# Moving the bias add of the second pass from VectorE to Pool

**Profiler page.** How to read it: one execution, slowest core, us unless ns; L and a number is a source line. 1 busy time by engine, 2 the same in 40 slices (tenths; PEclk the granted TensorE clock), 3 DMA queues, 4 the chain that set the end, 5 groups by cost and what they waited for, 6 DMA issues and landing times.

```text
span 364.0 us, 5566 instructions
## 1 busy us (share of the span) xinstructions
PE 345.1 (95%) x2070; PEld 221.3 (61%) x2070; DVE 271.0 (74%) x290; ACT 138.1 (38%) x128; POOL 40.5 (11%) x145
## 2 busy tenths in 40 slices
PE   0999999799998979999999999999999999999996
PEld 0999999799998963444444444444444444444443
DVE  0288887579865675778778788787787787887875
ACT  1355555355554523323323323333233233233330
POOL 2222222168322200000000000000000000000000
PEclk9999999899999998999999999999999999999999
DMA  8999999999999310999999999999999999999995
GB/s 309 384 320 417 417 415 415 415 417 414 421 412 335 116 53 8 299 351 377 340 366 370 342 395 322 406 336 388 365 375 337 384 321 301 314 294 303 320 294 226
DMA packets 33861, 121.89 MB, mean 335 GB/s; under 512 B 3762, under 2 KB 4019, under 8 KB 33843
## 3 DMA queue, kind: packets, MB, share of 16 engines
q1 hardware_dynamic: 33696, 121.13, 91.9%
q10 hardware_dynamic: 146, 0.52, 0.4%
HBM read 79.69 MB, written 41.94 MB: 334 GB/s over the span
## 4 chain that ended last, share of the span: by engine, by line
PE 88%; DMA 7%; DVE 2%; issue 1%; ACT 1%; SPq 0%; POOLq 0%; ACTq 0%; POOL 0%
PE ps_o L325 61%; PE ps_y L309 26%; DMA slots<-in_ffn_wt 4%; DMA y_dram<-slots 2%; DMA slots<-in_cond_w 2%; DVE y_max L425 1%; PE ps_o L289 1%; ACT slots L380 1%; DVE y_max L460 0%; DVE w_max L434 0%; PE ps_o L284 0%; PE ps_y L361 0%; PE ps_o L361 0%; DVE x_q L462 0%; SPq L164 0%
## 5 line engine op out<-in xcount | busy, mean ns | idle before, releaser
L325 PE MATMUL ps_o<-w_qt,x_q 128*128 128x512 f16 x1016 | 220.5, 380 | 0.1
L325 PEld LDWEIGHTS ps_o<-w_qt,x_q 128*128 128x128 f16 x1016 | 99.6, 98 | 121.4 <-issue 1.4
L309 PE MATMUL ps_y<-w_sel,slots 128*128 128x128 f32 x1008 | 117.6, 281 | 10.7 <-POOL w_sel L242 8.8
L384 ACT ACTIVATE x_q<-slots,scal 128x1024 int16<-128x1024 f32 x62 | 71.2, 1148 | 144.4 <-PE ps_o L325 144.4
L309 PEld LDWEIGHTS ps_y<-w_sel,slots 128*128 128x128 f32 x1008 | 117.0, 198 | 11.0 <-issue 10.6
L486 DVE SCALAR_TENSOR_TENSOR slots<-ps_o,scal,slots 128x1024 f32<-128x1024 f32 (+1 forms) x65 | 81.9, 1263 | 44.3 <-PE ps_o L325 44.3
L425 DVE TENSOR_REDUCE y_max<-slots 128x1 f32<-128x1024 f32 x62 | 74.8, 1217 | 36.0 <-ACT slots L380 35.6
L380 ACT ACTIVATE slots<-ps_y 128x1024 f32<-128x1024 f32 x62 | 63.4, 1024 | 63.8 <-PE ps_y L309 60.8
L480 DVE TENSOR_TENSOR slots<-slots,bias 128x1024 f32<-128x1024 f32 x64 | 78.0, 1218 | 0.6 <-DMA slots<-in_x 0.6
L242 POOL COPY w_sel<-slots 64x64 f32 x128 | 29.9, 234 | 84.0 <-PE ps_y L309 73.9
L473 DVE TENSOR_SCALAR x_q<-x_q 128x1024 f16<-128x1024 int16 x63 | 26.4, 419 | 0.7 <-ACT x_q L384 0.7
(11 more groups left out here) (30 smaller groups left out, 14.8 us busy)
## 6 DMA issues: line engine op xcount, KB each, us to landing
slots<-in_x SPq DMA_DIRECT2D x125, 512.0 KB, 6.0
out<-slots SPq DMA_DIRECT2D x63, 512.0 KB, 6.6
y_dram<-slots SPq DMA_DIRECT2D x16, 512.0 KB, 8.9
slots<-y_dram SPq DMA_DIRECT2D x16, 512.0 KB, 7.3
slots<-in_ffn_wt SPq DMA_DIRECT2D x8, 512.0 KB, 9.7
slots<-in_cond_w ACTq DMA_DIRECT2D x1, 512.0 KB, 5.8
bias<-in_ffn_b SPq DMA_DIRECT2D x1, 512.0 KB, 14.2
slots<-in_x SPq DMA_DIRECT2D x2, 256.0 KB, 3.3
```

Of the source, the lines that this page charges most:

```text
L309: last = pe.matmul(ps_y[:, p % 2, c * P:(c + 1) * P], slots[:, p % RING, c * P:(c + 1) * P], w_sel[:, p % SELS, :], start=True, stop=True)
L325: return pe.matmul(ps_o[:, buf, half_out], x_q[:, buf, c * P:(c + 1) * P].bitcast(F16), w_qt[:, c, half_out], start=(c == 0), stop=(c == T ...
L384: act.activation(x_q[:, n % 2, :], y, ACT.Copy, scale=scal[:, 1:2]).then_inc(s_round, 1)
```

**Old kernel.**

| What | Value |
|---|---|
| Median of 3 runs | 366.36 us (364.61 to 366.75) |
| The profiled execution: time, span | 365.77 us, 364.0 us |
| PE busy | 345.1 us (95%) |
| DVE busy | 271.0 us (74%) |
| ACT busy | 138.1 us (38%) |
| POOL busy | 40.5 us (11%) |
| Bias adds on VectorE, L480 | 64, 1218 ns each |
| Large products, L325 | 1016, 220.5 us busy in all |
| Chain that ended last | PE 88%, DMA 7%, DVE 2% |
| Loads of x | 512 KB each, 6.0 us to landing |

**Task.**

```
W = weights[condition]                              # one 64x64 matrix per batch element, 16 to choose from
y = einsum('bct,bcd->bdt', x, W)                    # x: 128 x 64 x 1024, float32
input_scale = max(max(abs(y)) / 448, 1e-12)         # one maximum over all of y
y_q = round(clip(y / input_scale, -448, 448))
weight_scale = max(max(abs(weight)) / 448, 1e-12)   # weight: 1024 x 1024
weight_q = round(clip(weight / weight_scale, -448, 448))
out = einsum('bsi,oi->bso', y_q, weight_q) * (input_scale * weight_scale) + bias
result = x + out
```

**Patch.** The 64 additions of the bias to x leave VectorE's queue and are issued by Pool at the end of its own program. Pool first waits until all y are computed (`s_y`) and the bias is loaded, and then for each reloaded x; `finish(n)` on VectorE still waits for `s_biased`. The operands and the number of the operations are the same.

```diff
@@ @block.gpsimd
             with pool.Fori(11, GROUPS) as group:
                 select(group)
 
+            def add_bias(n):
+                if n >= 2:
+                    pool.wait_ge(s_xback[n % RING], 16 * (n // RING + (n % RING >= 2)))
+                xn = slots[:, x_slot2(n), :]
+                pool.tensor_tensor(xn, xn, bias[:, :], ALU.add).then_inc(s_biased, 1)
+
+            pool.wait_ge(s_y, RING + PAIRS)
+            pool.wait_ge(s_bias, 16)
+            for n in range(PAIRS):
+                add_bias(n)
+
@@ @block.vector
-            def add_bias(n):
-                if n >= 2:
-                    dve.wait_ge(s_xback[n % RING], 16 * (n // RING + (n % RING >= 2)))
-                xn = slots[:, x_slot2(n), :]
-                dve.tensor_tensor(xn, xn, bias[:, :], ALU.add).then_inc(s_biased, 1)
-
@@
             clip(1)
-            dve.wait_ge(s_bias, 16)
-            add_bias(0)
             for n in range(PAIRS - 2):
                 finish(n)
                 clip(n + 2)
-                add_bias(n + 1)
-            add_bias(PAIRS - 1)
             finish(PAIRS - 2)
```

**Outcome.** New time over old: 1.0171, so slower.

With the change the kernel took 372.23 us (370.74 to 372.87) against 365.82 us before, the median of four runs each: ratio 1.0171, 95% interval 1.0126 to 1.0217, so it is slower by 1.7%. The profiled execution took 372.87 us with a span of 370.9 us, the slowest of its four; the one before had 365.77 and 364.0 us.

The account below looks back on a forecast made before the run. The prediction took TensorE to bound the second pass. It added 2.5 us for second-pass stalls and 2.5 us for waits between the passes to 366.4 us, giving 371.4 us; predicted 371 us, range 366 to 379.

Parts of the forecast that it names:

- two terms of 2.5 us: Losses added to 366.4 us: 2.5 for TensorE stalls in the second pass, 2.5 for VectorE's small operations between the passes.
- Taking the adds from VectorE gains nothing: Second pass: 1.22 us leaves VectorE's queue each period, but behind finish and clip, off the path, so about no gain.
- Pool's price and its hold on VectorE: Pool's add takes 2.2 to 2.5 us, fitting in 3.46; a VectorE clip that meets it waits for its end.
- The stage between the passes: Pool's adds 0 and 1 start at about 134.3 us; two small VectorE operations wait 1 to 1.5 us each, costing 2 to 3.
- The second pass: Clips fit by 0.5 us; loads landing 0.6 to 0.9 us later stall TensorE, 2 to 3 us over 64 pairs.
- the share of pairs: Second pass: one pair in five stalls TensorE, by 0.2 us each, over 64 pairs.

**Why the prediction was right, and which of its terms were not.**

**The main cause.** The kernel got slower because Pool's first three adds start as soon as the last y is done and meet VectorE's small operations between the passes, which are all on the path. Three of them took 2.35, 1.60 and 1.58 us instead of 0.28, 0.35 and 0.35: 4.55 us of waits, in a loss of 6.4 us. With only those three adds on Pool and the other 61 on VectorE the kernel took 371.84 us; with all 64 on Pool, but none before the first two pairs were clipped, 367.56; the kernel before took 366.35 beside them.

**The total.** Forecast 371 us, with 366 to 379 as the range, and 0.62 for a loss of over 1%. Measured 372.23 us, ratio 1.0171. That it came out so near is luck: of its two terms of 2.5 us one was too small and the other too large.

**Taking the adds from VectorE gains nothing: right.** The add stood behind finish and clip in VectorE's queue, and TensorE never waited for it. With 78.0 us of adds gone from VectorE and none early, the ratio was 1.0039 (1.0006 to 1.0072), no gain.

**Pool's price and its hold on VectorE: right.** The prediction had a VectorE operation that meets an add of Pool wait for the add's end. The estimate for the add was 2.2 to 2.5 us, and it measured 2.36. A clip that meets an add waits for its end: clips rose from 0.42 to 1.27 us. With every add cut in halves of about 1.27 us, three waits of 4.55 us in all shrank to 1.32 us, though Pool's work between the passes was no shorter (7.46 against 6.98 us). The Trainium skill ("SBUF — State Buffer", Who interferes with whom) says that whichever starts first keeps the shared port pair for its whole instruction, and that a VectorE instruction in a 2-port mode (one that uses both its read ports for one input), or with two inputs in SBUF while Pool reads SBUF, contends. The waits here agree, the 128x128 product with two SBUF inputs among them (1.60 against 0.35 us); so do the operations that didn't wait, the reduces (0.69 us beside Pool and without) and the finish with one input in PSUM (1263 ns in both). The order of starting shows too: after the change one clip began 0.03 us ahead of an add, and there the clip kept its 0.42 us and the add took 2.59 instead of 2.36.

```profile
240.51 0.42 DVE L484 TENSOR_SCALAR x_q<-x_q 128x1024 f16<-128x1024 int16 x1
240.54 2.59 POOL L279 TENSOR_TENSOR slots<-slots,bias 128x1024 f32<-128x1024 f32 x1 [2.26 <-DMA slots<-in_x]
```

**The stage between the passes: mis-sized.** The prediction put two waits of 1 to 1.5 us there, 2 to 3 us in all, from the operation that started at 135.05 us on, behind adds 0 and 1. It took Pool's start for 134.3 us; in the trace of before the last y product was done by about 132.7 us, and after the change Pool's first add starts 0.18 us behind the reduce to `part_max`, which gathers the maxima of the first 63 pairs. Add 2 was ready too, so three adds run without a gap, 6.98 us. Three operations are met, of which only the last is the one of 135.05: it and the one before it wait 1.23 and 1.25 us, the size predicted, and the first, which wasn't counted, waits 2.07, nearly a whole add. The waits were 4.55 us, and the stage as a whole, from that reduce to the second finish of the second pass, took 18.12 us instead of 13.64.

**The second pass: mis-sized the other way.** The prediction gave it 2 to 3 us, one pair in five stalling by 0.2 us. TensorE waited for a clip once, 0.3 us, and the stretch from the second finish to the end grew by 0.43 us (217.72 to 218.15). A period is 3.46 us, and the finish and an undisturbed clip need about 1.20 + 0.42 of it, so a clip can wait 1.84 us for nothing. The longest one took 2.50 us, a wait of 2.50 - 0.42 = 2.08, so even the worst case exceeds the slack by about 0.25 us, and only loads that land in that narrow stretch reach it. The step that failed is the share of pairs: one in five was a guess at how loads spread, which the trace of before didn't support, and it was one clip in 63; the next longest took 2.15 us. With all adds on Pool and none early TensorE waited 0.5 us, with only add 0 early 0.3.

**What stays open.** The waits alone don't give the whole loss; a part goes with TensorE's clock. With only add 0 early, which makes VectorE wait 2.07 us, the kernel took 370.18 us, 4.1 above the kernel before and 2.6 above the one with all adds late. In the profiles the stretch from the reduce to `part_max` to the second finish took 16.28 us there and 12.46 with all adds late. Of these 3.8 us the wait is 2.07, and the seven filler matmuls ahead of the first product took 3.19 us at 1.2 GHz instead of 1.67 at 2.4 (2.23 in the kernel before, where the clock was low from about 136.9 to 140.2 us). With adds 0, 1 and 2 early and the rest on VectorE the stretch took 19.46 us, 5.8 above the kernel before, with 4.56 us of waits and again 3.19 for the fillers.

The runs point the same way. With all adds late the ten runs differ with their mean granted clock: 365.4 to 366.2 us at 0.994 or 0.995, 367.3 to 368.3 at 0.990 or 0.991, 369.0 to 369.6 at 0.986; the profile quoted is of a run of 366.15 us, one of the fastest. The four runs of the change had 0.981 to 0.986, the fifteen of the kernel before 0.991 to 1.000. No run here held the clock fixed, so its share of the 6.4 us isn't shown.

**What to carry to other kernels.**

Before work moves to an idle engine, look at what its first instructions will run beside, not only at the steady state: a queue that has nothing to do starts at once, here into the one serial stage in which every operation of VectorE counts. Where VectorE and Pool must overlap, price a wait as up to one whole Pool instruction per contending VectorE instruction, and compare it with the slack of that stretch: 1.84 us of slack swallowed the waits of 62 of 63 clips, 0.85 us each on average, and with no slack at all three waits made most of the loss. A start held back by one wait took most of it away, and shorter Pool instructions took a good part.

**What the runs showed of the hardware that was not expected.**

- After the same idle time of TensorE between the passes (2.17 us), the granted clock fell to 0.50 in the profile of the kernel before and stayed at 1.00 in that of the kernel with all adds late. From the reduce to `part_max` to the second finish these took 13.64 and 12.46 us, with no wait of VectorE for Pool between the passes in either. So one profile of such a stage can differ from the next by over 1 us with the same work on TensorE. In the kernel after the change TensorE stood idle for 6.7 us there, the clock fell at about 138.3 us and was back at about 145.1, before the first product of the second pass; there the product ran at 2.4 GHz, its finish 3.66 us behind its first matmul, against 4.68 before, where it began at 1.2.
- With Pool's adds cut in halves, a tensor_scalar of 128x1 from SBUF to SBUF took its usual 0.15 us, though it started 0.04 us behind the start of a half add; a 128x1 tensor_tensor beside the same half add took 0.97 us instead of 0.14, and a 128x128 tensor_scalar beside another 1.27 instead of 0.28. The 128x1 tensor_scalar is a single case, so close to the start of the half add that it isn't shown whether this form waits.
